# Second layer's routed feed-forward: tokens sorted by expert into tiles of 128 slots, in place of every expert on every token

### What does this kernel compute?

```python
BS, SLEN, DIM, HID, E, K = (2, 128, 256, 128, 8, 2)
xt = x.reshape(-1, dim)                       # 1024 tokens, normalised
scores = jax.nn.sigmoid((xt @ gate_w.T).astype(jnp.float32))
top_scores, sel = jax.lax.top_k(scores, K)
flat_sel = sel.reshape(-1)
order = jnp.argsort(flat_sel, stable=True)
token_idx = order // K
expert_sorted = flat_sel[order]
slot_scores = top_scores.reshape(-1)[order]
routed_x = xt[token_idx] * slot_scores[:, None].astype(xt.dtype)
out_r = jnp.zeros_like(routed_x)
for e in range(E):
    m = (expert_sorted == e)[:, None].astype(routed_x.dtype)
    h = jax.nn.silu(routed_x @ w1[e].T) * (routed_x @ w3[e].T)
    out_r = out_r + h @ w2[e].T * m
shared = jax.nn.silu(xt @ sw1.T) * (xt @ sw3.T) @ sw2.T
out = shared.at[token_idx].add(out_r)
...
x = x + _L1_xattn_ref(...)
x = x + _L1_ffn_ref(_layernorm(x, axis=-1), ...)
x = x + _L2_xattn_ref(_layernorm(x, axis=-1), ...)
```

### Which lines change?

The last layer's functions are made general (`sparse_*`, with a record `p` of the layer's sizes), and the second layer uses them too, with 8 + 15 = 23 tiles and one shared expert (8 shared steps). The rows are weighed before the scatter. Of the routing, the first half's norm, logits and choice run in the tail of the second layer's attention. The buffer in DRAM is blanked by a DMA during that attention; the constants for it are made once, there. The code of the dense form is removed, and the last layer's own path is the same but for these names.

```diff
+class Sparse:
+    def __init__(self, tag, first, shared, routed, share, gate, bias):
...
+        self.weighed_rows = bias is None
+        self.wide = D + 2
+        self.tiles, self.steps = routed + MORE, NT * shared
+        self.loads = [(0, 1), (1, 1), (2, 2), (4, 3)] + [(n, 4) for n in range(7, self.tiles, 4)]
+SPARSE1 = Sparse("f1", 1 + E0, 1, E1, 1.0, "gate1", None)
+SPARSE3 = Sparse("f3", 1 + E0 + 1 + E1, 2, E3, 0.1, "gate3", "bias3")

+def blank_sync(k, p):
+    q, on, b = k.q, k.on_q, k.blank
+    xs = k.nc.dram_tensor(f"{p.tag}_xs", [p.tiles * P, p.wide], F32, kind="Internal").ap()
+    by_tile = xs.rearrange("(t p) d -> p t d", p=P)
+    zeroed, numbered = k.landing("xs_zeroed"), k.landing("xs_numbered")
+    on.wait_ge(*b.ready.at(5))
+    q.dma_start(by_tile, under(b.zero[:, 0:p.wide], p.tiles)).then_inc(*zeroed.one())
+    on.wait_ge(*zeroed.at(1))
+    q.dma_start(by_tile[:, :, D:p.wide], b.tails[:, 0:p.tiles, 0:p.wide - D]).then_inc(*numbered.one())
+    return xs, numbered.at(1)

 # layer1_attention_tensor, in the loop over the tiles
+        if r == NT:
+            for i in range(HALF):
+                for ready in rows_of(s4)[i]:
+                    on.wait_ge(*ready)
+            on.wait_ge(*s["rot_copied"].at(2 * H1))
+            for j in range(DC):
+                turns(k, [(k.bank[NEXT1[j]][:, c * P:(c + 1) * P], k.rows[:, c, j * P:(j + 1) * P])
+                          for c in range(HALF)]).then_inc(*s4["turned"].one())
+        if r == NT + 1:
+            on.wait_ge(*s["score_added"].at(2 * NT))
+            logits_tensor(k, SPARSE1, s4, 0)

 # layer1_attention_vector, in the loop over the tiles
+            if i == NT - 2:
+                on.wait_ge(*s4["turned"].at(1))
+                v.tensor_copy(k.cols[:, 0, 0:BANK], k.bank[NEXT1[0]][:]).then_inc(*s4["cols_v"].one())
+            if i == NT - 1:
+                limit_vector(k, SPARSE1, k.route1, s4, 0)
+                choose_vector(k, SPARSE1, k.route1, s4, 0, s["masks_zeroed"].at(1))
+                weights_vector(k, SPARSE1, k.route1, s4, 0)
             on.wait_ge(*s["mixed"].at(i + 1))
             v.tensor_tensor(k.x[:, i, :], k.x[:, i, :], k.bank[i % 2][:, 0:D], ALU.add).then_inc(*s["x_added"].one())
+            half, place = divmod(i, HALF)
+            on.wait_ge(*s["x_added"].now())
+            v.bn_stats(k.moments[half].stats[:, place, :], k.x[:, i, :]).then_inc(*step.one())
+            if i == HALF - 1:
+                gathered_moments_vector(k, k.moments[0], HALF, s4["norm_var"])
+            if i == HALF:
+                norm_rows_vector(k, s4, 0, k.x, k.rows)

 # layer1_attention_scalar, after its loop
+    power_scalar(k, k.route1, s4, 0)

 # sparse_ffn_vector, its beginning
+    if p.weighed_rows:
+        sparse_facts_vector(k, p, m)
+        gathered_moments_vector(k, k.moments[1], HALF, s4["norm_var"])
+        norm_rows_vector(k, s4, 1, k.x, m.rows)
...
+    limit_vector(k, p, m, s4, 1)
+    choose_vector(k, p, m, s4, 1, facts)
+    if p.weighed_rows:
+        weights_vector(k, p, m, s4, 1)
+    inner(0, p.share)
+    inner(1, p.share)

 # sparse_ffn_scalar
+            if p.weighed_rows:
+                on.wait_ge(*s4["weighted"].at(half + 1))
+                for c in range(TOP):
+                    ins = a.activation(m.wide[c][:, i, 0:D], m.rows[:, i, :], ACT.Copy, scale=m.weight[:, i, c:c + 1])
+                ins.then_inc(*s["rows_paired"].one())

 # tile_expert: a tile behind the first p.routed takes the slot of the tile p.routed before it
+    if n >= p.routed:
+        return tile_expert(k, p, m, s, n - p.routed)[0], [s[f"more{n - p.routed}_in"].at(1)]

 # sparse_ffn_sync: the weights of those tiles
     for t in range(MORE):
+        unit = k.q.value_load(m.owner[0:1, t:t + 1], min_val=p.first + p.shared, max_val=p.first + p.shared + p.routed - 1)
         on.wait_ge(*s["closed"].at(t + 1))
+        slot, _ = tile_expert(k, p, m, s, p.routed + t)
         q.dma_start(slot[:], k.expert_dram[bass.ds(unit, 1), :, :].rearrange("e p u -> (e p) u")).then_inc(
+            *s[f"more{t}_in"].one())

 # sparse_ffn_pool: the scatter
     for i in range(NT):
-        on.wait_ge(*s["weighted"].at(K3 * (i // HALF + 1)))
+        on.wait_ge(*s4["weighted"].at(i // HALF + 1))
+        on.wait_ge(*s["rows_paired"].at(i + 1))
+        for c in range(TOP):
+            g.indirect_dma_start(m.xs, rows(ap=m.slot[:, i, c:c + 1], axis=0), m.wide[c][:, i, :], None).then_inc(
+                *s["scattered"].one())

 # build
         layer1_attention(k)
+        blank1 = blank_sync(k, SPARSE1)
         l1_scope.close()
-        layer1_ffn(k)
+        sparse_ffn(k, SPARSE1, k.route1, k.rows, blank1)
```

More of the change, by code:

```diff
@@ L1392, in layer1_attention_scalar, with layer1_attention_pool @@
             soft_power_scalar(k, s, m.soft, r - 1, 1.0)
-def layer1_attention_pool(k, m, s):
+        if r == NT - 1:
+            norm_rows_scalar(k, s4, 0, k.x, k.rows, m.x_out)
+        if r == NT:
+            k.on_a.wait_ge(*s4["turned"].at(2))
+            k.a.activation(k.cols[:, 1, 0:BANK], k.bank[NEXT1[1]][:], ACT.Copy).then_inc(*s4["cols_a"].one())
+    power_scalar(k, k.route1, s4, 0)
+def layer1_attention_pool(k, m, s, s4):
     g, on, soft = k.g, k.on_g, m.soft
@@ L1419, in layer1_attention_pool @@
                 rotate(1)
+            if r == NT - 2:
+                norm_moments_pool(k, s4, 0)
+            if r == NT - 1:
+                norm_rows_pool(k, s4, 0, k.x, k.rows, m.x_out)
 def split_vector(v, on, src, kept, high, kept_signal, high_signal):
@@ L1470 @@
[L1470 to L1497, removed]
@@ L1500 @@
[L1500 to L1513, removed]
@@ L1696, in dense_pool @@
-def dense_pool(k, s, d):
-    g, on = k.g, k.on_g
-    def prepare(e):
-        slot, _ = expert_slot(k, d.first + e)
-        on.wait_ge(*s["w_kept"].at(e + 1))
-        g.tensor_tensor(d.low[e % 3][:], slot[:], d.kept[e % 2][:], ALU.subtract).then_inc(*s["w_low"].one())
-    for r in k.x_ready:
-        on.wait_ge(*r[0])
-    prepare(0)
-    normalise_pool(k, s, k.x, k.rows, k.x_ready)
-    split_cols_pool(k, s, d)
-    ident = k.c["ident"]
-    g.tensor_tensor(d.which[:], ident[0:2 * d.routed, 0:d.routed], ident[0:2 * d.routed, d.routed:2 * d.routed],
-                    ALU.add).then_inc(*s["which_ready"].one())
-    for n in range(d.steps):
-        e, half = divmod(n, 2)
-        on.wait_ge(*s["inner_kept"].at(n + 1))
-        g.tensor_tensor(d.inner_low[n % 3][:], d.inner[n % 2][:], d.inner_kept[n % 2][:],
-                        ALU.subtract).then_inc(*s["inner_low"].one())
-        if e + 1 < d.count and half == 0:
-            prepare(e + 1)
@@ L1807, in layer3_ffn @@
-def layer3_ffn(k):
-    with ExitStack() as scope:
-        sb = lambda name, shape, dt=F32: k.sb(name, shape, dt, scope)
-        m, s, s4 = k.route3, k.stage(SPARSE, behind=(NORM, AGAIN, AGAIN_COLS)), k.next_norm
-        for n, name in enumerate(("f3_experts_in", "f3_out_stored", *(f"f3_got{n}_in" for n in range(len(LOADS3))),
-                                  *(f"f3_back{n}_in" for n in range(GROUPS3)),
-                                  *(f"f3_more{n}_in" for n in range(MORE)))):
+TOP = 2
@@ new lines @@
+assert K1 == TOP and K3 == TOP
+MORE = (TOK * TOP - 1) // P
+SENT = 4
+GATE_BANKS = (4, 3)
+GROUPS = 4
+PER_GROUP = NT // GROUPS
+class Sparse:
+    def __init__(self, tag, first, shared, routed, share, gate, bias):
+        self.tag, self.first, self.shared, self.routed, self.share = tag, first, shared, routed, share
+        self.gate, self.bias = gate, bias
+        self.weighed_rows = bias is None
+        self.wide = D + 2
+        self.tiles, self.steps = routed + MORE, NT * shared
+        self.loads = [(0, 1), (1, 1), (2, 2), (4, 3)] + [(n, 4) for n in range(7, self.tiles, 4)]
+        assert sum(count for _, count in self.loads) == self.tiles
@@ new lines, in sparse_routing @@
+def sparse_routing(k, p, scope):
+    m, e = Box(), p.routed
+    sb = lambda name, shape, dt=F32: k.sb(f"{p.tag}_{name}", shape, dt, scope)
+    m.logits, m.scores, m.biased = (sb(name, [P, NT, e]) for name in ("logits", "scores", "biased"))
+    m.best = sb("best", [P, NT, 8])
+    m.where = sb("where", [P, NT, 8], U32)
+    m.where_f = sb("where_f", [P, NT, 8])
+    m.hits = sb("hits", [P, NT, TOP, e])
+    m.mask = [sb(f"mask{n}", [P, NT + 1, e], BF16) for n in range(NT // HALF)]
+    m.earlier, m.all_of = sb("earlier", [P, P], BF16), sb("all_of", [P, P], BF16)
+    m.chosen = sb("chosen", [P, NT, TOP, e])
+    m.weight = sb("weight", [P, NT, TOP])
+    m.total = sb("total", [P, NT])
+    m.steps = sb("steps", [P, HALF * TPB - 1])
+    m.first = sb("first", [P, e])
+    m.lower = sb("lower", [P, e, e])
+    return m
@@ new lines, in sparse_ffn @@
+def sparse_ffn(k, p, m, rows, blank):
+    with ExitStack() as scope:
+        sb = lambda name, shape, dt=F32: k.sb(f"{p.tag}_{name}", shape, dt, scope)
+        s, s4 = k.stage(SPARSE, behind=(NORM, AGAIN, AGAIN_COLS, GATE)), k.next_norm
```

(205 more changed lines are left out.)

601 lines of the change are left out of this document (131 added, 470 removed).

### Where does the old version spend its time?

The page is one execution under the profiler, slowest core; times in us unless marked ns, Lnnn a source line. Parts: engine busy times, 40 slices in busy tenths (PEclk is TensorE's granted clock), DMA queues, the critical chain, the costliest instruction groups (busy, mean ns, idle before and its releaser), DMA issues. The chain is left out here.

```text
span 1233.3 us, 18029 instructions
## 1 busy us (share of the span) xinstructions
PE 1032.6 (84%) x5923; PEld 822.9 (67%) x5923; DVE 797.1 (65%) x1994; ACT 625.0 (51%) x1758; POOL 536.5 (43%) x567
## 2 busy tenths in 40 slices
PE   4957897088975898569999999999999889897794
PEld 2534554045654687558888888988898768586583
DVE  3774222265555588887888888887887588656243
ACT  1432343002111221768888879788887654643252
POOL 1523476335443254434454554554444145442353
PEclk9968899588996799679999999999999899987897
DMA  9111698500000000401010110101000052004574
GB/s 382 62 47 37 166 220 193 128 1 1 1 13 14 13 1 5 158 1 57 1 57 5 54 50 8 57 1 57 2 22 2 1 194 43 2 1 180 191 263 150
DMA packets 46349, 87.44 MB, mean 71 GB/s; under 512 B 9776, under 2 KB 30288, under 8 KB 44592
## 3 DMA queue, kind: packets, MB, share of 16 engines
q1 hardware_dynamic: 38880, 73.41, 18.1%
q0 software_dynamic: 7376, 12.87, 4.5%
HBM read 67.11 MB, written 18.08 MB: 69 GB/s over the span
## 5 line engine op out<-in xcount | busy, mean ns | idle before, releaser
L3040 POOL TENSOR_TENSOR a_p<-a_p,a_tot 128x128 f32<-128x128 f32 x64 | 50.9, 814 | 206.4 <-DVE a_tot L2652 206.4
L200 PE MATMUL bank<-a_w_high,a_in 128*128 128x128 f32 (+1 forms) x512 | 124.2, 285 | 7.2 <-DVE a_in L2252 6.0
L200 PE MATMUL bank<-a_w_low,a_in 128*128 128x128 f32 (+1 forms) x512 | 120.2, 281 | 0.0
L200 PEld LDWEIGHTS bank<-a_w_high,a_in 128*128 128x128 f32 x512 | 99.3, 194 | 9.3 <-issue 4.8
L200 PEld LDWEIGHTS bank<-a_w_low,a_in 128*128 128x128 f32 x512 | 99.4, 194 | 0.0
L2703 DVE TENSOR_REDUCE a_top<-bank 128x2 f32<-128x512 f32 (+1 forms) x96 | 56.9, 601 | 32.2 <-PE bank L2505 19.7
L2874 ACT ACTIVATE a_qn<-bank,a_q_shift,a_q_rstd 128x128 f32<-128x128 f32 x128 | 48.2, 460 | 41.8 <-POOL a_q_shift L256 41.8
L2681 DVE TENSOR_SCALAR a_qn<-bank,a_qk_minus,a_qk_rstd 128x128 f32<-128x128 f32 x192 | 64.1, 404 | 6.4 <-POOL a_qk_rstd L253 3.4
L2505 PE MATMUL bank<-a_kt,a_qt 128*128 128x256 f32 x256 | 66.9, 407 | 0.0
L200 PE MATMUL bank<-a_proj_high,a_catq 128*128 128x256 f32 x256 | 63.9, 288 | 0.9 <-issue 0.9
L200 PE MATMUL bank<-a_proj_low,a_catq 128*128 128x256 f32 x256 | 61.6, 279 | 0.0
(11 more groups left out here) (446 smaller groups left out, 3195.5 us busy)
## 6 DMA issues: line engine op xcount, KB each, us to landing
expert<-in_experts SPq DMA_DIRECT2D x42, 384.0 KB
f_expert<-in_experts SPq DMA_DIRECT2D x23, 384.0 KB, 7.0
third_shelf<-in_groups SPq DMA_DIRECT2D x8, 1024.0 KB, 6.4
third_shelf<-in_groups SPq DMA_DIRECT2D x8, 512.0 KB, 4.1
f_xs<-l_zero SPq DMA_DIRECT2D x1, 3999.0 KB, 19.0
l_expert<-in_experts SPq DMA_DIRECT2D x10, 384.0 KB
f_got<-f_xs SPq DMA_DIRECT2D x6, 516.0 KB, 8.2
l_weights<-in_l SPq DMA_DIRECT2D x1, 2784.0 KB, 21.3
```

Of the source, the lines that this page charges most:

```text
L200: ins = pe.matmul(out, lhs, rhs, start=start and n == 0, stop=stop and n == len(pairs) - 1, skip_group_check=shared)
L3040: g_.tensor_tensor(cross_probs(m, ti), cross_probs(m, ti), over(m.tot[n % 2][:, first:first + HPG], SC), ALU.mult).then_inc(*s["cross_weig ...
```

### What were the times without the change?

| | before |
|---|---|
| median of three runs | 1235.02 us (1231.05 to 1236.1) |
| profiled execution, own time | 1234.59 us |
| profiled execution, span | 1233.3 us |
| mean granted TensorE clock | 0.91 |
| busy: PE / DVE / ACT / POOL | 1032.6 / 797.1 / 625.0 / 536.5 us |

### Faster or slower?

Faster: a run takes 2.5% less time than it did.

The kernel after takes 1202.57 us (median of 4 runs, 1201.35 to 1203.98) against 1233.45 us for the kernel before in the same comparison (4 runs): a ratio of 0.975, with a 95% interval of 0.9723 to 0.9776. It is faster by 31 us. The profiled execution of the kernel after took 1201.35 us, its span is 1200.1 us and its mean granted clock 0.906.

What follows compares the result with a forecast made beforehand. The second layer's feed-forward, all on the path, was priced by the last layer's: 117.7 - 13 - 4 + 4 + 2 = 107 us against 127.5, about 21 us less. Predicted 1214 us, between 1201 and 1227.

Steps and rivals of the forecast that it cites:

- The choice of experts ahead of the attention's last addition: Second layer's attention: choosing the first half's experts early, on DVE, adds an estimated 4 us.
- The start of the tiles: Second layer's feed-forward: with eight shared steps, not sixteen, reads landing in 4.8 us decide; tiles start some 4 us sooner.
- The tiles' price: Second layer's feed-forward: tiles 1.58 us apart as in the last layer; 23 instead of 31 save 13 us.
- The start of the third layer: Third layer's start, following an idle PE with a lower clock: an estimated 2 us more.
- The way to the other side: Second layer's tiles: contention slows fifteen weight reloads, 29 us come back, time 1243 us; slower by over 0.5%: 0.04.

### Why the prediction held, with a larger gain than forecast

**The main cause of the measured outcome is the second layer's feed-forward itself: it took 127.5 us before and 98.1 after, 29.4 of the 31 us by which the median fell.** In a second comparison, on one chip, the kernel fell by 28.2 us (1231.74 to 1203.5). Two parts of the change share the 29.4. With the routing of the first four tiles of tokens, and the norm's statistics of all eight, put back behind the attention, the stage took 107.8 and 106.3 us in two profiles. So the sorted form alone took away some 20 us, and the early routing 8 to 10 more.

**How the sorted form gains.** The dense form ran 9 experts on 8 tiles of tokens, 72 units, in the 78 us in which TensorE was full: 1.08 us a unit, each product made of three matmuls on split parts. The sorted form runs 23 tiles of 128 slots in float32, 1.66 us apart on average, and 8 shared steps (the shared expert on one tile of tokens each) beside the scatter of rows to DRAM. A tile is half as dear again as a unit, but tiles and steps are 31 together, not 72. The tiles took 36.5 us from the first one's turn, in which TensorE transposes its rows, to the last one's (406.7 to 443.2). What was lost again is latency: 8.1 us in which TensorE waited for the sorted rows and 18 us from the last tile's turn to the last sum. With eight blank tiles more, the stage grew by 16.0 us, 2.7 of it a wait for weights, so each tile is on the path.

**The direction and the way of reckoning were right.** The prediction took the last layer's feed-forward, which has the sorted form already, as the price (117.7 us) and took off what is smaller here. It put the gain at about 21 us and the time at 1214 us, between 1201 and 1227. The measured 1202.57 us lies 1.6 us above the lower end: 31 us were gained, 28 in the second comparison. The tiles and the latencies that it read from the last layer are the ones that came; four terms of the sum were off, three of them towards a larger gain.

**The steps that were off are terms of the sum.** From the 117.7 us, the parts measure as follows. The two rows under the stage's sum lie outside the stage; for them the first two columns are the second layer's own lengths before and after.

| part | last layer before | second layer after | forecast of the difference | measured |
|---|---|---|---|---|
| last addition to the first scatter | 19.9 | 19.2 | 0 | -0.7 |
| scatters, up to the first read back | 21.6 | 22.0 | 0 | +0.4 |
| first read back to the first tile | 9.7 | 2.2 | -4 | -7.5 |
| first tile's turn to the last one's | 47.3 | 36.5 | -13 | -10.8 |
| last tile's turn to the last sum | 19.2 | 18.2 | 0 | -1.0 |
| sum of the stage | 117.7 | 98.1 | -17 | -19.6 |
| attention's first addition to its last (early choice) | 67.0 | 67.8 | +4 | +0.8 |
| stage's end to the third layer's first addition | 491.0 | 491.6 | +2 | +0.6 |
| all | | | -11 | -18.2 |

Taken from 127.5 us, the forecast leaves a gain of about 21 us and the measured parts one of 28.0, near the 28.2 of the second comparison. That the first one showed 31 is not explained; its interval reaches from 27.6 to 34.2.

- *The choice of experts ahead of the attention's last addition* was put at 4 us and cost 0.8: from the attention's first addition to its last 67.0 us passed before and 67.8 after. With the early routing undone it was 66.9 and 67.0. VectorE had been waiting there for TensorE, and the choice filled the wait: ahead of the last addition VectorE waited 5.9 us for TensorE before, and not at all after; the two waits left after, 1.4 us at most, are for the two additions ahead of it. These are the lines of VectorE's waits in the kernel before, from 350 to 364 us,

```profile
DVE x L1365 <- PE bank L200: 8.6, 3, 5.9
```

  and in the kernel after, from 350 to 365 us:

```profile
DVE x L1363 <- PE bank L200: 2.7, 2, 1.4
```

- *The start of the tiles* was put 4 us sooner than in the last layer, with 4.8 us for a read back to land, and came 7.5 us sooner. The 4.8 us are the median of eighteen reads of the last layer, eight of them of results; the first tile waits only for the first read of sorted rows, and that one let it start 2.2 us after its issue, with the other reads still on their way. In the last layer the sixteen shared steps had hidden this, lasting until the first tile's turn.
- *The tiles' price* was put at 1.58 us, the mean of the last layer, so that eight tiles fewer would save 13 us; 10.8 were saved. In both layers the tiles follow each other at 1.63 us once they run. The difference of 2.2 us lies at the start: from the first tile's turn to the fourth's it took 3.2 us in the last layer, where the granted clock was 1.00, and 5.4 here, where TensorE came from a wait of 8.1 us and the clock was 0.50 at first. These are the stretches of the kernel after:

```profile
406.00:410.00 4.00, 3.13 (x9) 2.16 (x10) 0.85 (x2) 0.00 (x0) 0.00 (x0) 0.50 0.97 296
410.00:414.00 4.00, 4.00 (x20) 3.28 (x19) 1.52 (x5) 1.22 (x6) 0.00 (x0) 0.74 1.05 348
414.00:418.00 4.00, 4.00 (x24) 3.42 (x23) 1.87 (x6) 2.00 (x7) 2.04 (x3) 1.00 0.89 243
```

  The Trainium skill states in TensorE: Matmul & The Clock Gate, Part 1, that the default state is throttled and activity releases it. The trace agrees, with 0.50 behind the wait and 1.00 from 414 us on, while the tiles run.
- *The start of the third layer* was put 2 us later for an idle TensorE. The clock was indeed lower (0.59 in the 18 us from 462, against 0.70 in the 18 us from 491.8 before), but the way from the stage's end to that layer's first addition was 491.6 us against 491.0. TensorE was busy only 6.93 of those 18 us, with VectorE at 15.16.

**The way to the other side did not come.** The prediction named the loads of weights only eight tiles ahead as what could turn the change into a loss. Without these loads the stage took 99.4 us, not less than 98.1, and TensorE did not wait for one in the changed kernel. The lead was enough. With eight blank tiles more one such wait of 2.7 us appeared, but a larger read back was under way there (1548 KB, against 516), so how much the lead has to spare is not shown.

**What stays open.** The profiled execution before held a fall of TensorE's clock in the last attention, worth 6 us (130.3 us against 124.2), which the one after did not. With only the constants for blanking the buffers moved to where the change makes them, the kernel before showed none, at a time that is the same within its interval. With the early routing undone, which leaves the constants there, one profile of two showed it. So making them there does not prevent the fall; whether it comes less often is not shown. It came each time at a wait of TensorE for VectorE of 1.1 us, and the six profiles without it hold the same wait, with the clock at 1.00 behind it. With the early routing undone the executions spread over 12 us, those of the changed kernel over 3.5. What decides when the clock falls was not found; it may be why the medians (13.1 us between the two) and the stages (8 to 10 us) do not agree closer on the worth of the early routing.

### What carries over to other kernels?

When a form of a stage already runs elsewhere in the same program, its rows are the best price for it; but take each part by what ended its wait there, because a part that was hidden there (the read back, behind sixteen shared steps) shows its own length only where the cover is gone. Count the units of work before and after as well as the price of one: a unit that is half as dear again still wins when fewer than half remain. Add the latencies of the new form, too: here 8.1 us ahead of the tiles and 18 behind the last one's turn. Work added to a tail can be nearly free where it fits into a wait that its engine has there (0.8 us here, in a wait of 5.9), and the waits of the kernel before tell how much fits.

### What did the runs show of the hardware?

In the profiled execution before, TensorE's granted clock was 1.00 over 10 us in which it was busy all the time, and then 0.57 over 10 us in which it was busy 8.91, with one wait of 1.09 us at which the clock fell to 0.50; that attention took 6 us longer. The same instructions, with the same wait (1.09 to 1.11 us), ran at 1.00 in six other profiles, so single profiles of this program carry some 6 us of such difference, and a comparison of two profiled spans (33.2 us here) should be taken apart by stage before it is set beside the medians (31 and 28 us).
